# A four-layer network on one core: the first depthwise tap and a row copy go from VectorE to ScalarE, two casts become one, and the four engines' order of steps is written anew

### Which function is being tuned?

```python
# L0: graph layer; every pixel looks for its 9 nearest of 784 pooled nodes
hx = bn(conv1x1(x, fc1)); y = mean of 2x2 blocks of hx
dist = |xn|^2 - 2 xn.yn + |yn|^2 + rel_pos            # 3136 x 784
_, nn_idx = top_k(-dist, 9)
msg = max over the 9 of (y[nn_idx] - hx)
score_map = bn(conv1x1(gelu(bn(conv1x1(interleave(hx, msg)))))) + x
x = bn(conv1x1(gelu(bn(conv1x1(score_map))))) + score_map
# L1: 48 -> 288 channels, 3x3 depthwise, 288 -> 48, plus x
x = x + bn(conv1x1(relu(bn(depthwise3x3(relu(bn(conv1x1(x))))))))
# L2: in each of 49 windows of 8x8 pixels, 9 nearest of the 64 nodes of the window
idx = top_k(-dist(nodes, nodes), 9)
h = max over k of gelu(affine(ew @ [x_i, x_j - x_i])); x = conv1x1(h) + x
# L3: 48 -> 96 channels, shift and shuffle, 3x3 depthwise, gate, 96 -> 48
out = shuffle(shift(silu(bn(conv1x1(x)))))
out = silu(bn(depthwise3x3(out)) + bn(out * id_w))
out = out * sigmoid(w_exp @ relu(w_red @ mean(out)))
x = silu(bn(conv1x1(out)) + x)
```

### Which lines change?

Three pieces of work and the order strings are touched.

- The first of the nine passes of L3's depthwise (a multiplication by the first tap, without an accumulator) is an ACT activation with a scale; DVE does the eight others.
- The two copies of the image's rows at the start of the round are ACT activations.
- The cast of L2's neighbour numbers is one instruction over all four groups of windows for two (groups 0 to 2 with 128 partitions, group 3 with 64); the tile is zeroed once at the start, and `widx_ready` counts to one a strip.
- `ORDER` of SP, PE, ACT and DVE spells another interleaving of the same streams.

```diff
 ORDER = {
     "SP": (
-        "A73KH42K3I12K6I6K12I6H17K"),
+        "A73KH48K3I6K3I6K15I6H17K"),
     "PE": (
-        "eSaebeSaebeaSebeMaSbabMaSbabMaSbabMpSaTbaMTbSa2g2TbgaMSrbrTaSMrTSpbrMaSbraSrbMraSbMHaSHbHaMSp2Hb2HMa"
+        "eSaSebeaSebeaebeMaSbaMbaSbabMaSbapMbaSbaSMbaT2gSbMgTaSbra2TrSpMbrTaSMrTSrbraSMrbaSbMHaSHbHMaSp2Hb2HM"
...
     "ACT": (
-        "eaebeaebea9febeMa9hba9fbMababM9ha9fbabMpaT9fbaM9hTba2g2TbgMasbTsMasTpbMasbsasbMasbMHab2HaMp2Hb2HaM2H"
+        "ceaefbeahebea8fe8hfhbeMabaM8f8hbafhbabMa9fbapM8hba8fbaMbaT2gbMgaTbsa2TspMbTsMasTsbasMsbabMHab2HaMp2H"
...
     "DVE": (
-        "ce6K8fKhKhKhKhfhKhGKhfKfhfKfhKfKfhfKhfKGhfKhfKfhKfKhfKhfKfGhKfKhfKhfKfhKfhKfGKfhfKhfKhfKfhKfKhGKhKqK"
-        "3TKg6KG2K3gKs5KsG2Ks2K4T3KqKGKs6Ks2KGs5Ks4KG3KH6KGKH4KqKHKGH3KH2KGKHqH2KGK2NH4KNT3KGK3N3K3TKNK5BGK3N"
+        "e8K2fKfKfKf2hfhfhfhfhKhGhKh3K2h2fhfhfhfhfKfhGKfhKfh3K2f2hfKfhfKfhKGfKhfKhfKhK2fhKfKGhfKfKfKfKfKfKqKG"
+        "Kg9KG3K3gK3T4KsKGKs4Kq4KsG2Ks2K4Ts3KGs2Ks7KG5KH5KG2KH4KqKH2KGKH3KH2KGKHqH2KGK2NH4KNT4KG3N3K3TK5BNKG6"
...
@@ ACT
+            def copy(_):
+                rows = xin[:, :].rearrange("p (r two c) -> p two r c", two=2, c=SIDE)
+                for h in range(2):
+                    act.activation(xrows[64 * h:64 * h + C, :].rearrange("p (r c) -> p r c", c=SIDE), rows[:, h],
+                                   ACT.Copy).then_inc(S["x1_copied"], 1)
...
             def l3_depthwise(i):
                 s, k = divmod(i, K)
+                if k == 0:
+                    act.wait_ge(S["e_stored"], 4 * min(STRIPS, s + 2))
+                    act.wait_ge(S["lines_zeroed"], 4)
+                    if s >= 2:
+                        act.wait_ge(S[f"o_stored{s % 2}"], s // 2)
+                    act.activation(taps3[s % 2].rearrange("p (r c) -> p r c", r=ROWS),
+                                   hp3[:, ROWS * s:ROWS * s + ROWS, 0:SIDE], ACT.Copy,
+                                   scale=tap3[:, 0:1]).then_inc(S[f"o_summed{s % 2}"], 1)
                 if k == K - 1:
@@ DVE
+                done(dve.memset(wi[:, :, :], 0))
...
-            def copy(_):
-                rows = xin[:, :].rearrange("p (r two c) -> p two r c", two=2, c=SIDE)
-                for h in range(2):
-                    dve.tensor_copy(xrows[64 * h:64 * h + C, :].rearrange("p (r c) -> p r c", c=SIDE),
-                                    rows[:, h]).then_inc(S["x1_copied"], 1)
...
-                    full = WINDOWS // 2
                     if s >= 2:
                         dve.wait_ge(S["widx_stored"], 32 * (s - 1))
-                    dve.tensor_copy(wib[s % 2][:, 0:full, :], wi[:, 0:full, 0:K]).then_inc(S["widx_ready"], 1)
-                    dve.tensor_copy(wib[s % 2][0:WIN, full:, :], wi[0:WIN, full:, 0:K]).then_inc(S["widx_ready"], 1)
+                    dve.tensor_copy(wib[s % 2][:, :, :], wi[:, :, 0:K]).then_inc(S["widx_ready"], 1)
...
-                if k == 0:
-                    dve.wait_ge(S["e_stored"], 4 * min(STRIPS, s + 2))
-                    if s <= 1:
-                        dve.wait_ge(S["lines_zeroed"], 4)
-                    if s >= 2:
-                        dve.wait_ge(S[f"o_stored{s % 2}"], s // 2)
-                    dve.tensor_scalar(acc, src, tap3[:, 0:1], None, ALU.mult).then_inc(S[f"o_summed{s % 2}"], 1)
-                else:
+                if k >= 1:
                     dve.wait_ge(S[f"o_summed{s % 2}"], K * (s // 2) + k)
```

More of the change, by code:

```diff
@@ L150 @@
     "SP": (
-        "A73KH42K3I12K6I6K12I6H17K"),
+        "A73KH48K3I6K3I6K15I6H17K"),
     "PE": (
-        "eSaebeSaebeaSebeMaSbabMaSbabMaSbabMpSaTbaMTbSa2g2TbgaMSrbrTaSMrTSpbrMaSbraSrbMraSbMHaSHbHaMSp2Hb2HMa"
-        "S2Hb2Hp2HMSN2HNHMSN2TH2NTBNMSTBSN2TB2NTNTN2T3B2NTEBMSTEBNE2TETETEM3B2TEMNTBSEYTEB2NM2E2TNET3BENMTE2N"
-        "SB2TYBETENTE3BE2TETEMNMTE2NSBEYBN2T3E3BTETM2E2TBEBTENTY3BE2T2EM2ETEBTB3ETYEMETET2E2TEYTET3EYTN2Bg"),
+        "eSaSebeaSebeaebeMaSbaMbaSbabMaSbapMbaSbaSMbaT2gSbMgTaSbra2TrSpMbrTaSMrTSrbraSMrbaSbMHaSHbHMaSp2Hb2HM"
+        "aS2Hb2Hp2HMSN2HNHMSN2TH2NTBNSTBMSBN2T3BT2NBTBN2TEMTST3BNE2T2NMETETEMNESE2TNBTEBTYE2NE2T3BENEMTEMNSTE"
+        "2NEBYEB2TENETE3BMTEN2TEM2NTBEBYTEN2T3BETMETEN2T2ETMEYBEBTE2TE3BETEMETBYBET2ETET2E2TETETEY5EYTN2Bg"),
     "ACT": (
-        "eaebeaebea9febeMa9hba9fbMababM9ha9fbabMpaT9fbaM9hTba2g2TbgMasbTsMasTpbMasbsasbMasbMHab2HaMp2Hb2HaM2H"
-        "b2Hp2HM2HNHNHM2TNTNHNTBNTBMN2T2NTN3T2NT4BTBEMNT2E2TETE3TEMNT4BEBTMEYNTEMNENE2TENTEMNT4B2TENBNTYETET2"
-        "E2TENMTMENT4BE2TNBNEYT3ETETM2E4B2TBENTNETY2TE2TENEM2E4B2TBE2T2ETEYEMETET2E2TEYTET3EYzT3Bg"),
+        "ceaefbeahebea8fe8hfhbeMabaM8f8hbafhbabMa9fbapM8hba8fbaMbaT2gbMgaTbsa2TspMbTsMasTsbasMsbabMHab2HaMp2H"
+        "b2HaM2Hb2Hp2HM2HNHNHM2TNTNHNTBNBTMN2TN4BTNB4TEMTNTNE2TMETE2NTEM2TEN4BTEBTENYTENEN2T2EMNTMENTE4B2TEBN"
+        "YENT2ETENMTEN2T4BMEBTENYN3TETETMENTENE2TE4BMTEYBNE3TETETETEMTE4B2TBYET2ETET2E2TETETEY5EYzT3Bg"),
     "DVE": (
-        "ce6K8fKhKhKhKhfhKhGKhfKfhfKfhKfKfhfKhfKGhfKhfKfhKfKhfKhfKfGhKfKhfKhfKfhKfhKfGKfhfKhfKhfKfhKfKhGKhKqK"
-        "3TKg6KG2K3gKs5KsG2Ks2K4T3KqKGKs6Ks2KGs5Ks4KG3KH6KGKH4KqKHKGH3KH2KGKHqH2KGK2NH4KNT3KGK3N3K3TKNK5BGK3N"
-        "4K4TNKT4OGO2KXKO3T3BXBXB2XO3NG4TKXT2KN2OX3OXZGO4B3TXB2XO3NXKGKNKXK2O4T2OXKTK3BZBXBX3TX3OXG3NXKGK3ONX"
-        "KO4TKXKOK3BZ2BXT2XOGO2X3TKXK3OK3N5BXKOKXZKO4TNGKOKXOTXOXOTXOXO5BTOXOGXTZO4X4O3TOXO2XO2XZX4T3XZN6e"),
+        "e8K2fKfKfKf2hfhfhfhfhKhGhKh3K2h2fhfhfhfhfKfhGKfhKfh3K2f2hfKfhfKfhKGfKhfKhfKhK2fhKfKGhfKfKfKfKfKfKqKG"
+        "Kg9KG3K3gK3T4KsKGKs4Kq4KsG2Ks2K4Ts3KGs2Ks7KG5KH5KG2KH4KqKH2KGKH3KH2KGKHqH2KGK2NH4KNT4KG3N3K3TK5BNKG6"
+        "KO4T3BTB3NBX2OG3TN3O2KXOXKXG2O4T3NXKOXKOTN2KXO4BZ3TB3XG2OX3NKXGK2ONOKXK4TOXKOXKZ4BTBG2X3NXOXOK3TNGX4"
+        "OKXK4BZB4TXTGXOX3NOKXOK3TNKXOKGXOX3OXZO5B5T2XOXGT3XT3O3BZ2BT2OXOXOX3T3X5O2X4TOXZO5XZN6e"),
 }
@@ L443, in l2_index @@
                 if j == 0:
-                    sp.wait_ge(S["widx_ready"], 2 * s + 2)
+                    sp.wait_ge(S["widx_ready"], s + 1)
                     if s >= 2:
@@ L676, in l2_tables @@
                         if s >= 1:
-                            pe.wait_ge(S["widx_ready"], 2 * s)
+                            pe.wait_ge(S["widx_ready"], s)
                         elif head_runs[0]:
@@ L965, in _ @@
                     "unit": l0_unit, "message": l0_message, "tail": l0_tail,
-                    "l1_expand": l1_expand, "l1_depthwise": l1_depthwise, "l1_project": l1_project,
+                    "copy": copy, "l1_expand": l1_expand, "l1_depthwise": l1_depthwise, "l1_project": l1_project,
                     "l2_nodes": l2_nodes, "l2_tables": l2_tables, "l2_gather": l2_gather, "l2_out": l2_out,
@@ L1170, in l2_topk @@
                     if s >= 1:
-                        dve.wait_ge(S["widx_ready"], 2 * s)
+                        dve.wait_ge(S["widx_ready"], s)
                     for g, n in pairs:
@@ L1265, in _ @@
             does = {"hx": l0_features, "norms": l0_norms, "unit": l0_unit, "topk": l0_topk, "gmax": l0_max, "tail": l0_tail,
-                    "copy": copy, "l1_add": l1_add, "l2_nodes": l2_nodes, "l2_tables": l2_tables,
+                    "l1_add": l1_add, "l2_nodes": l2_nodes, "l2_tables": l2_tables,
                     "l2_one_hot": l2_one_hot, "l2_max": l2_max,
```

### Where does the old version spend its time?

How to read it: one execution, slowest core, us unless ns; L and a number is a source line. 1 busy time by engine, 2 the same in 40 slices (tenths; PEclk the granted TensorE clock), 3 DMA queues, 4 the chain that set the end, 5 groups by cost and what they waited for, 6 DMA issues and landing times.

```text
span 6458.1 us, 75847 instructions
## 1 busy us (share of the span) xinstructions
PE 5690.1 (88%) x22144; PEld 2848.3 (44%) x22144; DVE 5291.2 (82%) x11999; ACT 3602.0 (56%) x6567; POOL 3581.7 (55%) x3625
## 2 busy tenths in 40 slices
PE   3569999898999989899998989899898989999885
PEld 2224545454444545444454544445454544544342
DVE  4647998888898888889888888898888889898626
ACT  1122756657474655747465564747556474755545
POOL 0757656474756647374665747476574747656100
PEclk9659899989999898999989999999989899898887
DMA  1212222232223223222322322222232222222000
GB/s 27 63 37 63 49 65 56 48 72 45 67 45 69 51 49 70 44 67 44 71 52 51 66 47 67 51 65 51 54 66 45 67 49 66 49 58 59 14 14 17
DMA packets 266210, 340.97 MB, mean 53 GB/s; under 512 B 136480, under 2 KB 199584, under 8 KB 264096
## 3 DMA queue, kind: packets, MB, share of 16 engines
q1 hardware_dynamic: 143392, 239.06, 13.7%
q0 software_dynamic: 115200, 86.93, 9.6%
q10 hardware_dynamic: 7168, 9.64, 0.6%
HBM read 322.39 MB, written 12.95 MB: 52 GB/s over the span
## 4 chain that ended last, share of the span: by engine, by line
POOL 32%; PE 27%; issue 19%; DVE 12%; ACT 6%; DMA 4%; DVEq 0%; SPq 0%; POOLq 0%; ACTq 0%
POOL gathered_nodes L492 32%; PE ps_bank L627 7%; PE ps_bank L707 4%; PE ps_scores L558 3%; DMA gathered_nodes<-pooled_nodes,neighbours 3%; ACT l_hidden_padded L926 2%; PE ps_bank L721 2%; DVE l_tap_sums L1240 2%; PE ps_bank L526 1%; PE ps_bank L518 1%; PE ps_bank L640 1%; DVE neighbours L1103 1%; DVE layer_space L1212 1%; PE ps_l L600 1%; DVE best_scores L1100 1%
## 5 line engine op out<-in xcount | busy, mean ns | idle before, releaser
L492 POOL DMA_INDIRECT gathered_nodes<-pooled_nodes,neighbours x3600 | 3533.7, 982 | 1898.1 <-issue 1040.8
L627 PE MATMUL ps_bank<-l_hidden_padded,l_tap_diagonals 128*128 128x392 f32 (+1 forms) x3840 | 1428.0, 522 | 81.0 <-ACT l_hidden_padded L833 80.5
L707 PE MATMUL ps_bank<-one_hot,layer_space 128*96 128x288 f32 x3136 | 968.6, 433 | 119.1 <-ACT edge_space L905 57.1
L627 PEld LDWEIGHTS ps_bank<-l_hidden_padded,l_tap_diagonals 128*128 128x128 f32 x3840 | 724.4, 194 | 762.5 <-ACT l_hidden_padded L833 221.4
L843 ACT ACTIVATE layer_space<-ps_bank,bn_shift,bn_scale 128x392 f32<-128x392 f32 (+1 forms) x320 | 220.5, 689 | 1030.6 <-PE ps_bank L627 1030.6
L558 PE MATMUL ps_scores<-y_unit_augmented,x_unit_augmented 97*128 97x512 f32 (+3 forms) x1600 | 732.5, 587 | 15.7 <-DVE scores L1087 13.0
L707 PEld LDWEIGHTS ps_bank<-one_hot,layer_space 128*96 128x96 f32 x3136 | 462.8, 167 | 587.2 <-issue 323.0
L1240 DVE SCALAR_TENSOR_TENSOR l_tap_sums<-l_hidden_padded,l_taps,l_tap_sums 128x448 f32<-128x448 f32 x896 | 580.5, 676 | 4.9
L1087 DVE TENSOR_TENSOR scores<-ps_scores,rel_tile 128x784 f32<-128x784 f32 (+1 forms) x400 | 388.2, 970 | 151.7 <-PE ps_scores L558 126.5
L558 PEld LDWEIGHTS ps_scores<-y_unit_augmented,x_unit_augmented 97*128 97x128 f32 (+1 forms) x1600 | 323.3, 215 | 411.5 <-issue 311.8
L905 ACT ACTIVATE layer_space<-ps_bank,l_shift,packed_vectors 96x288 f32<-96x288 f32 x800 | 426.9, 582 | 105.3 <-PE ps_bank L707 53.5
(11 more groups left out here) (178 smaller groups left out, 8722.2 us busy)
## 6 DMA issues: line engine op xcount, KB each, us to landing
rel_tile<-rel_dram SPq DMA_DIRECT2D x384, 392.0 KB
gathered_nodes<-pooled_nodes,neighbours POOLq DMA_INDIRECT x3600
x_image<-window_index_table SPq DMA_DIRECT2D x112, 288.0 KB
x_image<-window_index_table SPq DMA_DIRECT2D x112, 216.0 KB
l_hidden<-x_dram SPq DMA_DIRECT2D x16, 588.0 KB, 6.3
x_image<-x_dram SPq DMA_DIRECT2D x16, 588.0 KB, 6.4
out_dram<-out_strip ACTq DMA_DIRECT2D x112, 84.0 KB, 2.0
rel_tile<-rel_dram SPq DMA_DIRECT2D x16, 196.0 KB
```

Of the source, the lines that this page charges most:

```text
L492: pool.indirect_dma_start(gath[t % FLIGHT][0:tile_width(t), k, :], None, ytab, bass.IndirectOffsetOnAxis(idx[0:tile_width(t), t, k:k + 1], ...
L627: last = pe.matmul(bk[2 + i % 2][:, 0:(z - a) * SIDE], diag1[:, c, m, dx, :], hp[:, c, m:m + z - a, dx:dx + SIDE], start=(m == 0 and dx == ...
L707: pe.matmul(edge_bank(q)[0:2 * C, 0:HALF * K], ba[s % 2][:, u, :], oh[e % 4][:, i * HALF:(i + 1) * HALF, :], start=True, stop=True).then_i ...
```

### How long did it take before?

| | before |
|---|---|
| time, median of 3 runs | 6469.55 us (6459.47 to 6482.16) |
| profiled execution | 6459.89 us, span 6458.1 us |
| mean granted TensorE clock | 0.905 |
| PE busy | 5690.1 us (88%) |
| DVE busy | 5291.2 us (82%) |
| ACT busy | 3602.0 us (56%) |
| POOL busy | 3581.7 us (55%) |
| DMA | 52 GB/s over the span |

### What happened to the run time?

Change in run time: -0.77%.

| | before | after |
|---|---|---|
| time, median of 5 runs | 6465.49 us (6459.09 to 6482.16) | 6416.44 us (6405.92 to 6426.3) |
| ratio | | 0.9923, 95% interval 0.9902 to 0.9943 |
| span of the profiled execution | 6458.1 us | 6414.7 us |
| mean granted TensorE clock | 0.905 | 0.910 |

A forecast was written before the change was run, and what follows sets the result against it. The prediction took DVE together with PE as the limit. Of 72 us less DVE work and 81 us idle, perhaps 65 us come through, less 30 us for later round starts: -35 us, 6435 us, range 6360 to 6510.

The forecast's parts named there:

- The sum behind it: Whole kernel: of 72 us off DVE and 81 us idle, perhaps 65 us come through, less 30 us for later starts: -35 us.
- the case that ends on the other side: In-order ACT holds up PE's banks or DVE's second tap; 2.5 us at round start, 2 us mid-round; 6510 us; slower: chance 0.23.
- DVE sets the pace together with PE: Rounds, especially where taps run: DVE busy 38.0 and PE 38.2 of 40 us; perhaps 65 us of relief come through.
- some of the idle 81.1 us before the first tap can go: Before DVE's first taps: 81.1 us idle, 58.7 awaiting ACT's emptying of the accumulator; first tap early on ACT recovers some.
- the copy on ACT costs 25 to 35 us of later round starts: Round start: ACT's two row copies delay the fourth layer's first expansion, 1.5 to 2.5 us on the path, 15 rounds.
- The prices of the instructions: Moved pieces: first taps 65 to 75 us on ACT, copies at most 2.0 us each, second cast 20.7 us off DVE.

### Why the time was right and the reasons were not

The prediction was 6435 us from 6469.55 (-0.5%), in the range 6360 to 6510, with "faster" as the likeliest outcome; the ratio measured 0.9923 (-0.8%). The sum behind it was wrong, and that the time fell into the range is luck: the sum's 35 us for the moved work would be a ratio of 0.9946, the moved work without the new order has 0.9985 (0.9962 to 1.0009), and what brought the gain had no term.

**The main cause is the new interleaving of the streams.** The kernel before with the new order strings and no work moved has ratio 0.9891 (0.9856 to 0.9927) to the kernel before; the moved work with the old order, only the new ACT steps placed ahead, has 0.9985 (0.9962 to 1.0009). The changed kernel with the first tap back on DVE has 0.9916, with the row copy back on DVE 0.9909, with everything in place 0.9923: three intervals that overlap. The granted clock isn't the cause: in runs with the same mean clock of 0.912 the kernel before took 6479.26 us and the one with the new order alone 6418.52. The prediction's sum named no term for the order, and gave it a part only in the case that ends on the other side.

**Where the order's time is.** From the start of the first row copy to that of the last, in the kernel before and in the kernel with the new order alone (PE, PEld, DVE, ACT, POOL busy us, granted clock, DMA share, GB/s):

```profile
471.50:6051.60 5580.10, 5169.33 (x20562) 2604.56 (x20562) 4850.00 (x10986) 3327.93 (x6061) 3363.96 (x3390) 0.93 0.26 57
```

```profile
463.70:5999.00 5535.30, 5156.15 (x20562) 2609.86 (x20562) 4875.55 (x10985) 3302.21 (x6061) 3355.24 (x3390) 0.93 0.26 57
```

45 us of this stretch are gone, about 3.0 us from each of 15 rounds, and 31.6 of them are idle time of PE (410.8 to 379.2 us) at the same granted clock of 0.93. DVE's idle time falls from 730.1 to 659.8. PE's waits in the kernel before (us in total, times, longest):

```profile
PE ps_messages L567 <- DVE gathered_max L1110: 130.2, 63, 10.3
PE ps_bank L627 <- ACT l_hidden_padded L833: 80.5, 102, 2.8
...
PE ps_bank L707 <- ACT edge_space L905: 57.1, 133, 0.9
...
PE ps_bank L707 <- ACT layer_space L905: 40.6, 85, 2.4
PE ps_l L600 <- ACT ffn_hidden L820: 39.7, 49, 1.0
```

and with the new order alone:

```profile
PE ps_messages L567 <- DVE gathered_max L1110: 104.7, 62, 10.3
...
PE ps_bank L627 <- ACT l_hidden_padded L833: 53.1, 56, 2.8
PE ps_bank L707 <- ACT edge_space L905: 34.9, 87, 1.0
PE ps_l L595 <- DVE score_map L1119: 30.9, 36, 1.5
PE ps_scores L558 <- DVE scores L1087: 30.5, 26, 5.6
...
PE ps_bank L707 <- ACT layer_space L905: 18.0, 57, 0.9
...
PE ps_l L600 <- ACT ffn_hidden L820: 4.4, 5, 1.1
```

PE waited in short pieces, 0.4 to 0.8 us on average for ACT and 2.1 us for DVE's gathered maxima, each for ACT or DVE to finish one tile between two dependent matmuls. The new string puts other or more steps between some of these pairs: from the feed-forward's first product to its second, PE's steps of the sixth strip were `TENT` and are `TMEYBEBT` (T is the stream that the feed-forward belongs to, the other letters are other streams). That the added steps are what shortens each of the waits isn't shown one by one. The wait for the feed-forward's Gelu goes from 39.7 to 4.4 us, those of the third layer's edges from 97.7 to 52.9, that of the depthwise from 80.5 to 53.1 and that for the gathered maxima from 130.2 to 104.7: 133 us less in these five. Other waits grow (the two that stand new in the list, from 6.2 to 30.9 and from 13.0 to 30.5), and PE's idle time over the whole span falls by 42 us, from 768.0 to 726.3. The same five waits come to 202 us in the changed kernel and to 341 with the moved work in the old order, for 348 before: they go with the order and not with the work.

**Step: "DVE sets the pace together with PE", so that 65 us of its relief come through.** This is the step that failed. A DVE that is busy 38 of 40 us looked like a limit. Yet with 86 us of its work gone and the old order, the time moved by 10 us, within the noise (ratio 0.9985, interval 0.9962 to 1.0009): DVE's wait for PE's scores rose from 126.5 to 160.4 us and a wait of 104.6 us for ACT's first tap came in for the 81.1 us before the old one. And with the first tap given back to DVE in the new order, 53 us more of its busy time, the time didn't rise by anything that can be told from noise. The work came off, and DVE's inputs arrived when PE and ACT came to them in their orders.

**Step: some of the idle 81.1 us before the first tap can go, with that tap on ACT.** It didn't. DVE idles 81.6 us before the second tap instead, for ACT. 58.7 of the 81.1 us had been for ACT's Silu to free the accumulator; now the wait is for the activation that stands behind that Silu in ACT's queue. With the new order alone and the tap still on DVE the idle time before the first tap is down to 52.5 us, so that moving the tap brings it back up:

```profile
L1237 DVE TENSOR_SCALAR l_tap_sums<-l_hidden_padded,l_taps 128x448 f32<-128x448 f32 x112 | 57.3, 512 | 52.5 <-ACT l_hidden L936 30.1 <-ACT l_hidden_padded L926 22.4
```

**Step: the copy on ACT costs 25 to 35 us of later round starts.** Half seen: over twelve rounds ACT empties the fourth layer's first bank 1.4 us later than with the copy on DVE, just under the 1.5 to 2.5 that were forecast. What failed is that this lies on the path. The round's first gather starts 15.4 us after POOL's first work either way, PE's waits for those banks are 67.5 us in all against 66.3, and the kernel with the copy back on DVE is no faster (0.9909, interval 0.9874 to 0.9945, against 0.9923). These intervals are too wide to exclude 25 us by the times alone; the delay in the trace allows 22 us at most (1.4 us in 15 rounds), and no sign of them was found.

**The case that ended on the other side** put the delay of 2.5 us at the start and 2 us in the middle of a round at a time of 6510 us. By its own terms, over 15 rounds, it is 67 us and 6537.

**The prices of the instructions were right.** The first tap takes ACT 660 ns (70.8 us in all; 65 to 75 were estimated), the copy 1509 ns (at most 2.0 us were estimated), and the cast gave back 18.4 us (20.7). The Trainium skill, "ScalarE: Activation LUTs", section "What ACT_TABLE_LOAD costs", gives an activation with immediate scale and bias 186 ns and 0.833 ns an element, and 93 ns more for an operand of one value a partition. By that page 1568 elements are estimated at 1492 ns and the tap, whose scale is such an operand, at 652 ns; the trace agrees, with 1509 and 660.

**What stays open.** Which of the exchanges in the new order carries the gain isn't shown: the two halves, cut at the start of the third layer, each lose 0.5% (1.0049 and 1.0051) where the whole gains 1.1%. Each half brings its own smaller waits (the depthwise 53.1 us with the new order up to that point, the edges' 36.8 and 17.9 us with the new order behind it), but others grow, and the five waits above together fall to 294 and 259 us from 348 while PE's idle time doesn't (780.4 and 764.9 us). In their profiles PE's busy time is 49 and 83 us above the kernel before, at a mean clock of 0.909 and 0.891 (0.905 before). With the new order behind the cut all ten runs have a clock of 0.891 to 0.905, where the median of the kernel before beside them is 0.912. How much of the loss is the clock's wasn't tried. The new order with only DVE's and SP's or only PE's and ACT's strings wasn't run: in such a mixture an engine waits for a step that stands behind another's wait, and the kernel doesn't come to an end. The merged cast wasn't run by itself.

### What carries over to other kernels?

Where four in-order queues hand tiles to one another, 95% of busy time on an engine doesn't make its work worth its duration: taking 86 us off DVE brought a difference of 0.15% that is within the noise, while another order with no work moved brought 1.1%. If a change moves work and also rewrites the order, price the order as a term of its own, from the sum of the short waits of the fullest engine and from what they wait for. That sum is a bound and not a forecast: each half of the new order cut some of these waits (by 54 and 89 us of the five) and was slower. And order strings that belong together are one change: half of a good order was worse than the old one.

### What did the runs show of the hardware?

- DVE copies 1568 float32 values a partition in 971 ns (median in the kernel before) where ACT takes 1509, and multiplies 448 by a tap in 453 ns (median) where ACT takes 660 and where DVE itself takes 676 for a tap with an accumulator. The Trainium skill, "VectorE: DVE Perf Modes", section "Mode 2×_2P — use both read ports for one tensor", says that a copy or a multiplication with one source tensor in SBUF can give two results a cycle, and that an operation on two tensors can't; the trace agrees in direction, with 453 against 676 ns for the same 448 elements, a factor of 1.5 for the whole instruction. So the piece moved was the cheapest of the nine taps on DVE: ACT spent 70.8 us to save it 51.4.
- DVE's row copy isn't always so short. In the kernel before, three of the 32 took 3454 or 3455 ns: each ran beside POOL's copy of the features (3.6 us then, 2.8 us in most rounds) and ended 0.83 us behind it. On ACT all 32 row copies took 1507 to 1511 ns.
- In the profiles with the new order, PE's busy time over the same matmuls is 5675.0 and 5682.1 us with the first tap on DVE and 5708.4 and 5728.6 us with it on ACT; with the old order it is 5690.1 and 5718.0. Their mean granted clocks are, in the same order, 0.915 and 0.918, 0.910 and 0.908, then 0.905 and 0.913: among the four with the new order the clock goes with the busy time, among the two with the old order it doesn't. These are single profiles, and the cause wasn't looked for.
